# A three-stage decoder layer on one core: the first expert tile fixed to expert 0, its weights loaded and split in the stage before, w1 staged in two buffers

## The chip, the cores and the metric

One core of a Trainium2 chip runs the whole program. The metric is the device time of one execution in microseconds (us), as the median over several runs. Engines are named as in the profile: PE is TensorE (PEld its weight loads), DVE is VectorE, ACT is ScalarE, POOL is GpSimd, SP is SyncE, which here issues DMAs only.

## The reference

16 sequences of 256 tokens of width 256 pass through a self attention, a cross attention over a context of the same shape, and a mixture of 8 experts of which each token uses 2. Each of the three is followed by a residual sum and a layer norm. The change touches the end of the cross attention and the start of the experts:

```python
def _moe(x, Wr, br, W1, b1, W2, b2):            # x: 4096 rows of 256; W1: 8 x 256 x 1024; W2: 8 x 1024 x 256
    logits = xf @ Wr + br
    probs = jax.nn.softmax(logits, axis=-1)
    top_vals, top_idx = jax.lax.top_k(probs, 2)
    gates = top_vals / jnp.sum(top_vals, axis=-1, keepdims=True)
    h = jax.nn.gelu(jnp.einsum('td,edf->etf', xf, W1) + b1[:, None, :], approximate=False)
    y = jnp.einsum('etf,efd->etd', h, W2) + b2[:, None, :]
    w_te = jnp.sum(jax.nn.one_hot(top_idx, 8) * gates[..., None], axis=1)
    return jnp.einsum('te,etd->td', w_te, y)
x = _layernorm(x + _L0_attn_ref(...))
x = _layernorm(x + _L0_xattn_ref(ctx_1024, x, ...))
x = _layernorm(x + _L0_ffn_ref(x, ...))
```

## The kernel before, in words

The program has three phases, one after the other: `self_phase`, `cross_phase` (L1068) and `expert_phase` (L2020). Each is a block in which every engine has its own written-out program, and the engines meet through semaphores. Products are made to float32 precision from two parts of each operand: a "high" part (the value cast to float32r) and a "low" part (the value minus the high part). Three matmuls, high by high, high by low and low by high, stand for one product. So each weight tile that is loaded has to be cast (`..._hi`) and subtracted (`..._lo`) before TensorE may use it.

**The end of `cross_phase`.** The phase works through the 16 batches, and the last batch's output is finished after its loop: `residual_sum`, `x2_of` (L1618, the normalised rows x2), then on TensorE the transposes of x2 (L1824), on ScalarE their copy `take_x2_t` (L1463), the router's logits (L1815), and on VectorE `best_two` (L1665) and `list_places` (L1695), which choose each token's experts and its place in a list in DRAM. GpSimd writes the list with indirect DMAs (L1373). From the counts VectorE makes the plan of tiles (L1772 to L1789): 39 tiles of 256 list places, and for each its expert (`tile_expert`) and its first place (`tile_base`). `bound` holds 0, 256, 512, ...: expert e has a tile k if its count is greater than `bound[k]`.

**`expert_phase`.** Each tile goes through these steps:
- SyncE loads its list entries (`load_tokens`), w1 and w2 of its expert (512 KB halves, two each) and the two biases. Expert numbers and places are read from the plan by SyncE.
- GpSimd gathers the tile's 256 rows of x2 with two indirect DMAs (`gather`, L2244) and later scatters the results (`place_rows`).
- TensorE transposes the rows (`rows_transposed`, L2478, into `xt_bank`), makes the first product (L2491, 48 matmuls into four `h_bank`) and the second product (L2506, 48 matmuls into `y_bank`).
- ScalarE casts the transposed rows (`high_rows`, L2316) and w1 (`high_w1`, L2323), and makes the gelus and their high part (`gelus`, L2299).
- VectorE makes the low part of the rows (`low_rows`, L2372), of w1 (`low_w1`, L2390) and of the gelus (`low_hidden`, L2397), both parts of w2 (`high_w2` L2378, `low_w2` L2384), and adds the second bias (`take_y`).

w1 and w2 are staged in one buffer each (`w1_s`, `w2_s`). Their split parts lie in rings of three. So a load of w1 for tile t waits, half by half, until VectorE has split tile t-1's w1 out of the buffer, and the same holds for w2. SyncE's DMAs are issued in program order; one that waits holds back all behind it.

Every engine's program starts with the first tiles written out by hand and goes on with a `period` per tile: TensorE's is the first product of tile t+1, the transposes of tile t+2, the second product of tile t (L2520). ScalarE's is `high_w1(t+3)`, `gelus(t+1)`, `high_rows(t+2)` (L2331). VectorE's is `take_y(t-1)`, `low_w1(t+3)`, then the w2 split of tile t+2 and the low gelus of tile t+1 in turn, `low_rows(t+2)` (L2413). SyncE's first loads (L2186) are:

```python
            for n in range(RING):
                load_w1(Tile(0, n))
                load_b1(Tile(0, n))
                if n == 0:
                    sp.wait_ge(scattered.sem, scattered.at(B, scattered.per))
                    for k in range(RING):
                        load_tokens(Tile(0, k))
                load_w2(Tile(0, n))
                if n < 2:
                    load_b2(Tile(0, n))
```

The token loads wait for `scattered`: the list has to be in DRAM. After the last tile an output pass reads the scattered rows, weighs them by the gates, adds the residual and normalises.

Of the kernel before, what the change touches and what calls it, by code (L numbers as in the profile page):

```python
# [71 lines left out]
def decoder_layer(nc, x, ctx_in, mask, w_in_t, w_out_t, wq, wkv, wout, cols, rows, heads_rows, y_bias, wr,  # L72
# [5 lines left out]
    with stack:  # L78
# [18 lines left out]
        scattered = Signal(sem("scattered"), 16 * TC * TOP, 0)  # L97
        with ExitStack() as inner:
            def half(name, shape):
# [14 lines left out]
                       list_dram, ident, wq_s, wkv_s, wox, wr_s, col, row, pt[:, KC * INNER // N_KEYS:, :])  # L114
            cross_phase(nc, sem, passed, sig, ctx_in, mask, x1_dram[S:T + 2 * S, :], x2_dram, list_dram, ident, vx, pt, wq_s, wkv_s, wox, wr_s, col,
                        row, gates, counts, tile_base, tile_expert, slot_i, entry_i, scattered)
        expert_phase(nc, sem, passed, w1, b1, w2, b2, x2_dram, list_dram, out, ident, gates, tile_base, tile_expert, scattered)


def self_phase(nc, sem, passed, sig, x, w_in_t, w_out_t, wq, wkv, wout, wr, cols, rows, heads_rows, y_bias, x1_dram, list_dram,  # L120
               ident, wq_s, wkv_s, wox, wr_s, col, row, spare):
# [7 lines left out]
    with ExitStack() as stack:  # L129
# [11 lines left out]
        win_lo = sb("win_lo", [P, KC, 4 * D_EXP], F32R)  # L141
# [31 lines left out]
        q_t = sb("q_t", [P, EC, S])  # L173
        k_t = sb("k_t", [P, EC, S])
# [8 lines left out]
        q_parts = sb("q_parts", [P, HPC, EC, S], F32R)  # L183
        k_parts = sb("k_parts", [P, HPC, EC, S], F32R)
        v_a = sb("v_a", [P, TC, D_EXP])
        v_next = sb("v_next", [P, TC, D_EXP])
# [881 lines left out]
def cross_phase(nc, sem, passed, sig, ctx_in, mask, x1_dram, x2_dram, list_dram, ident, vx, pt, wq_s, wkv_s, wox, wr_s, col, row,  # L1068
                gates, counts, tile_base, tile_expert, slot_i, entry_i, scattered):
# [15 lines left out]
    with ExitStack() as stack:  # L1085
# [35 lines left out]
        ctx_raw = sb("ctx_raw", [P, TC, D])  # L1121
        x1_raw = sb("x1_raw", [P, TC, D])
        mask_raw = sb("mask_raw", [P, S // 4], I32)
        mask_add = sb("mask_add", [P, N_KEYS])
        zctx = sb("zctx", [P, TC, D])
        zlat = sb("zlat", [P, TC, D])
# [6 lines left out]
        wkv_lo = sb("wkv_lo", [P, KC, 2 * INNER], F32R)  # L1133
        wq_hi = sb("wq_hi", [P, KC, INNER], F32R)
        wq_lo = sb("wq_lo", [P, KC, INNER], F32R)
# [4 lines left out]
        whole = sb("whole", [P, WHOLES, 2 * S])  # L1140
# [81 lines left out]
        N_CONSTS, N_VCONSTS = 19, 4  # L1222
# [27 lines left out]
        def _(sp):  # L1250
# [32 lines left out]
            one_pass(B - 1, False)  # L1283
            sp.wait_ge(x2_ready.sem, x2_ready.at(B, 1))
# [3 lines left out]
            sp.wait_ge(x1_loaded.sem, x1_loaded.at(B - 1, 16))  # L1288
            sp.wait_ge(ctx_loaded.sem, ctx_loaded.at(B - 1, 16))
# [3 lines left out]
        def _(pool):  # L1293
# [14 lines left out]
            pool.wait_ge(consts, 14)  # L1308
            pool.tensor_copy(tile_no[:], tile_i[:]).then_inc(consts, 1)
            pool.tensor_copy(bound[:], bound_i[:]).then_inc(consts, 1)  # L1310
# [125 lines left out]
        def _(act):  # L1436
# [113 lines left out]
            take_values(B - 1, XC - 1)  # L1550
            take_x2_t(B)
# [4 lines left out]
        def _(dve):  # L1556
# [203 lines left out]
            for part in (residual_sum, x2_of, best_two, list_places):  # L1760
                part(B)
# [258 lines left out]
def expert_phase(nc, sem, passed, w1, b1, w2, b2, x2_dram, list_dram, out, ident, gates, tile_base, tile_expert, scattered):  # L2020
# [7 lines left out]
    with ExitStack() as stack:  # L2028
# [6 lines left out]
        def sig(name, per, start=None):  # L2035
# [8 lines left out]
        w1_s = sb("w1_s", [P, KC, F])  # L2044
        w2_s = sb("w2_s", [P, FC, D])
        w1_lo = [sb(f"w1_lo{i}", [P, KC, F], F32R) for i in range(RING)]
        w2_lo = [sb(f"w2_lo{i}", [P, FC, D], F32R) for i in range(RING)]
        b1_s = [sb(f"b1_s{i}", [P, FC]) for i in range(RING)]
        b2_s = [sb(f"b2_s{i}", [P, D]) for i in range(RING)]
        w1_hi = [sb(f"w1_hi{i}", [P, KC, F], F32R) for i in range(RING)]  # L2050
        w2_hi = [sb(f"w2_hi{i}", [P, FC, D], F32R) for i in range(RING)]
# [10 lines left out]
              for w in (w1_s, w2_s) for n in range(2)]  # L2062
# [16 lines left out]
        w1_loaded = [sig(f"w1_loaded{n}", 16, 0) for n in range(HALVES)]  # L2079
        w2_loaded = [sig(f"w2_loaded{n}", 16, 0) for n in range(HALVES)]  # L2080
# [20 lines left out]
        class Tile:  # L2101

            def __init__(self, r, n):
                self.r, self.n = r, n
                self.t, self.turn = r * (RING * H_RING) + n, r * H_RING + n // RING
                self.slot, self.half = n % RING, n % H_RING
                self.place, self.lap = n % (RING * H_RING), r + n // (RING * H_RING)
# [20 lines left out]
        def _(sp):  # L2128
# [57 lines left out]
            for n in range(RING):  # L2186
# [7 lines left out]
                if n < 2:  # L2194
                    load_b2(Tile(0, n))
# [383 lines left out]
```

## Time and profile before

| what | value |
|---|---|
| runs | 2494.71 us median of 3 (2494.22 to 2496.51) |
| the profiled execution | 2496.13 us, span 2494.4 us |
| PE busy | 2282.3 us (91%) |
| DVE, ACT, POOL busy | 1848.8 (74%), 1710.2 (69%), 1065.4 us (43%) |
| mean granted TensorE clock | 0.964 of full speed |
| DMA | 224.06 MB, mean 90 GB/s |

The page's picture of the span in 40 slices of 62.4 us shows the three phases by DMA: self attention 124 to 199 GB/s in the first nine slices, cross attention under 45, experts 177 to 242. Two slices stand out for TensorE, where cross attention ends and the experts begin:

```profile
PE   6899999994999999999999999999995499999990
PEclk9999999997999999999999999999997699999995
GB/s 199 141 132 127 130 132 132 133 139 44 18 18 8 10 17 18 9 9 17 18 18 9 9 17 18 13 5 17 18 9 9 177 227 237 242 228 235 242 201 210
```

Each digit of PE is the busy share of a slice in tenths (9 is 90% or more), PEclk the granted clock in tenths of full speed. The last slice is the output pass, in which TensorE has no work.

### The profile page before, as it was taken

To read this page: it belongs to the slowest core of one execution; us is meant where nothing else is said; L and a number is where in the kernel's file an instruction comes from. 1 tells how busy PE (TensorE), PEld (TensorE's weight loads), DVE (VectorE), ACT (ScalarE), POOL (GpSimd) and SP (SyncE) were. 2 spreads that over 40 slices of the span, in tenths; PEclk is the share of its full clock that TensorE was granted. 3 is DMA by queue.
4 is the path that set the end of the run, shared out by engine and by line. 5 is a ranking of instruction groups with operands and counts; after the bars stand their busy time and mean duration, and the time that the engine had idled before them with its cause. 6 is when DMAs were issued, how large, how long until landed. Compare 5 with 4: busy or idle time off the path is not lost. (4 is left out here: it accounts for less than half of the span.)

```text
span 2494.4 us, 61092 instructions
## 1 busy us (share of the span) xinstructions
PE 2282.3 (91%) x18072; PEld 1964.0 (79%) x18072; DVE 1848.8 (74%) x5340; ACT 1710.2 (69%) x4375; POOL 1065.4 (43%) x1098
## 2 busy tenths in 40 slices
PE   6899999994999999999999999999995499999990
PEld 5778887774888888788888888888874399999990
DVE  6888888885767777767777777767764478888866
ACT  5788888883676777677776777677763367667752
POOL 4455455445444434444343434444332244444434
PEclk9999999997999999999999999999997699999995
DMA  7655555561000000000000000000000577777766
GB/s 199 141 132 127 130 132 132 133 139 44 18 18 8 10 17 18 9 9 17 18 18 9 9 17 18 13 5 17 18 9 9 177 227 237 242 228 235 242 201 210
DMA packets 161003, 224.06 MB, mean 90 GB/s; under 512 B 33920, under 2 KB 127744, under 8 KB 160640
## 3 DMA queue, kind: packets, MB, share of 16 engines
q1 hardware_dynamic: 151008, 202.42, 29.0%
q0 software_dynamic: 9664, 20.53, 2.4%
q14 instruction: 79, 0.65, 0.1%
q8 instruction: 28, 0.46, 0.1%
q10 hardware_dynamic: 224, 0.00, 0.0%
HBM read 140.15 MB, written 24.01 MB: 66 GB/s over the span
## 5 line engine op out<-in xcount | busy, mean ns | idle before, releaser
L1453 ACT COPY x_pt<-x_work 128x512 f32<-128x512 f32 x512 | 263.0, 602 | 107.2 <-PE x_work L1925 107.2
L1350 POOL TENSOR_TENSOR x_ox_lo<-x_ox,x_ox_hi 128x256 fp32r<-128x256 f32 x129 | 127.2, 986 | 476.4 <-ACT x_ox_hi L1461 476.4
L501 ACT ACTIVATE prob<-prob,low 128x128 f32<-128x128 f32 (+1 forms) x512 | 229.3, 451 | 56.2 <-DVE low L728 56.0
L1941 PE MATMUL x_av<-x_pt,x_vx 128*64 128x256 f32 x2064 | 253.8, 388 | 1.9 <-ACT x_pt L1453 1.9
L1631 DVE COPY x_whole<-x_proj 128x512 f32<-128x512 f32 x192 | 132.4, 690 | 132.6 <-PE x_proj L1840 131.1
L1343 POOL TENSOR_TENSOR x_k_lo<-x_whole,x_k_hi 128x512 fp32r<-128x512 f32 x128 | 164.5, 1285 | 141.8 <-ACT x_k_hi L1494 136.1
L1941 PEld LDWEIGHTS x_av<-x_pt,x_vx 128*64 128x64 f32 x2064 | 138.7, 138 | 105.0 <-issue 50.6
L1447 ACT ACTIVATE wox<-wox,x_low 128x512 f32<-128x512 f32 x256 | 181.9, 712 | 52.8 <-DVE x_low L1651 52.8
L2310 ACT ACTIVATE h_t<-h_bank,b_s 128x256 f32<-128x256 f32 x312 | 130.8, 470 | 110.6 <-PE h_bank L2502 101.6
L2502 PE MATMUL h_bank<-xg_hi,w_hi 128*128 128x256 f32 x624 | 177.7, 285 | 23.8 <-DVE xg_lo L2375 22.2
L2261 POOL DMA_INDIRECT expert_rows<-y_s,tokens x78 | 100.7, 1291 | 229.6 <-DVE y_s L2410 211.6
L1651 DVE CUSTOM_DVE_ANT_0 wox<-x_work,x_mask_add 128x512 f32<-128x512 f32 x256 | 161.9, 688 | 30.0 <-PE x_work L1910 29.9
L2502 PE MATMUL h_bank<-xg_hi,w_lo 128*128 128x256 f32 x624 | 177.3, 284 | 0.0
L2502 PE MATMUL h_bank<-xg_lo,w_hi 128*128 128x256 f32 x624 | 177.2, 284 | 0.0
L2516 PE MATMUL y_bank<-w_hi,h_hi 128*128 128x256 f32 x624 | 176.7, 283 | 0.0
L2516 PE MATMUL y_bank<-w_lo,h_hi 128*128 128x256 f32 x624 | 175.2, 281 | 0.0
L2516 PE MATMUL y_bank<-w_hi,h_lo 128*128 128x256 f32 x624 | 174.7, 280 | 0.0
L1840 PE MATMUL x_proj<-x_keys_hi,x_wkv_hi 128*128 128x256 f32 x512 | 152.0, 297 | 6.7 <-POOL x_keys_lo L1329 5.7
L507 ACT COPY pt<-ptb 128x384 f32<-128x384 f32 x259 | 121.6, 470 | 35.4 <-PE ptb L953 35.3
L1840 PE MATMUL x_proj<-x_keys_hi,x_wkv_lo 128*128 128x256 f32 x512 | 145.5, 284 | 0.0
L1840 PE MATMUL x_proj<-x_keys_lo,x_wkv_hi 128*128 128x256 f32 x512 | 145.4, 284 | 0.0
L1447 ACT ACTIVATE x_more_probs<-x_more_probs,x_low 128x512 f32<-128x512 f32 x128 | 91.4, 715 | 76.4 <-DVE x_low L1651 76.4
(310 smaller groups left out, 8144.2 us busy)
## 6 DMA issues: line engine op xcount, KB each, us to landing
w_s<-w SPq DMA_DIRECT2D x156, 512.0 KB, 4.7
k_parts<-k_hi SPq DMA_DIRECT2D x128, 128.0 KB, 2.4
q_parts<-q_hi SPq DMA_DIRECT2D x128, 128.0 KB, 2.4
k_parts<-pos_parts SPq DMA_DIRECT2D x128, 64.0 KB, 2.4
k_parts<-k_lo SPq DMA_DIRECT2D x64, 128.0 KB, 2.4
q_parts<-q_lo SPq DMA_DIRECT2D x64, 128.0 KB, 2.4
w_s<-expert_rows SPq DMA_DIRECT2D x16, 512.0 KB, 4.8
b_s<-b SPq DMA_DIRECT2D x39, 128.0 KB, 3.0
```

Source lines behind the costliest of these rows:

```text
L501: ins = nc.scalar.activation(s, s, ACT.Exp, bias=low[:, u, c:c + 1], scale=-1.0, accum_out=den[:, u, c:c + 1])
L1343: pool.tensor_tensor(part_of(n, q_lo, k_lo), whole_of(n), part_of(n, q_hi, k_hi).bitcast(F32), ALU.subtract).then_inc(low_ready.sem, 1)
L1350: pool.tensor_tensor(ox_lo[:, m % 2, :], ox[:, m % 2, :], ox_hi[:, m % 2, :].bitcast(F32), ALU.subtract).then_inc(ox_ready.sem, 1)
L1447: nc.scalar.activation(slot, slot, ACT.Exp, bias=low[:, u:u + 1], scale=-1.0, accum_out=den[:, u:u + 1]).then_inc(exp_ready.sem, 1)
L1453: nc.scalar.copy(pt[:, PT_AT + u % QUAD, :], work[u % QUAD][:, :]).then_inc(pt_taken.sem, 1)
L1631: taken(dve.tensor_copy(whole[:, n % WHOLES, :], proj[f % 2][:, :]), f)
L1651: dve.tensor_tensor_reduce(prob_slot(u), work[u % QUAD][:, :], mask_add[:, :], -X_SCALE, 3.0e38, ALU.add, ALU.min, low[:, u:u + 1]).then_i ...
L1840: ins = matmul(out, lhs(i, k), rhs(j, k), start=(k == 0 and i + j == 0), stop=(k == KC - 1 and i == 1))
L1941: ins = matmul(av[DH_X * o:DH_X * (o + 1), 0:S], vx[:, n, DH_X * h:DH_X * (h + 1)], pt[:, u:u + 3:2, n * P:(n + 1) * P], start=(n == 0), s ...
L2310: ins = nc.scalar.activation(h_t[m % 2][:, n, :], h_bank[m][:, n * SLOTS:(n + 1) * SLOTS], ACT.Gelu, bias=b1_s[i][:, f:f + 1])
L2502: ins = matmul(h_bank[m][:, n * SLOTS:(n + 1) * SLOTS], w[a][:, k, f * P:(f + 1) * P], xs[z][:, k, :], start=(k == 0 and a + z == 0), stop ...
L2516: ins = matmul(y_bank[i][:, c * D:(c + 1) * D], h[a][:, f, c * P:(c + 1) * P], w[z][:, f, :], start=(f == 0 and a + z == 0), stop=(f == FC ...
```

## The change

- **Tile 0 is always of expert 0.** `bound[0]` becomes -1 for every expert, so an expert has its first tile even if no token chose it, and tile 0 is expert 0's. Its weights are therefore known before the routing.
- **Tile 0's weights are loaded and split in `cross_phase`.** SyncE loads w1 and w2 of expert 0 (one DMA of 1 MB, two of 512 KB) after the loads and the x2 store of the last pass and after the last value projection is made (`proj_filled`). ScalarE casts all four halves after its last attention copy, ahead of `take_x2_t`; VectorE subtracts all four between `x2_of` and `best_two`. Four buffers of the three phases share memory for this (`shared`, three pieces): the staging buffers lie where ctx_raw, x1_raw, zctx, zlat and whole were, the split parts where wkv_lo, wq_hi and wq_lo were.
- **w1 is staged in two buffers** (`w1_s[0]`, `w1_s[1]`, by tile number). A load of w1 is one DMA of 1 MB, waits for the split of tile t-2, and is asked for in the period of tile t-5 and no longer t-4. ScalarE waits once for the whole.
- **The first tiles' loads and splits stand in another order.** SyncE loads w1 of tile 1 first, then the tokens, then waits until the gathers of tiles 0 and 1 have landed before it issues w2 of tile 1 and the rest. ScalarE and VectorE have no weights of tile 0 in `expert_phase`.

```diff
+        shared = [keep(f"shared{n}", [P, 4 * INNER], F32R if n else F32)[:] for n in range(3)]
...
+        w1_views = [a.rearrange("p (k f) -> p k f", k=KC) for a in (
+            shared[0][:, 0:KC * F], shared[1][:, 0:KC * F], shared[1][:, KC * F:2 * KC * F])]
+        w2_views = [a.rearrange("p (k d) -> p k d", k=FC) for a in (
+            shared[0][:, KC * F:2 * KC * F], shared[2][:, 0:FC * D], shared[2][:, FC * D:2 * FC * D])]
...
@@ cross_phase, SyncE
             one_pass(B - 1, False)
+            sp.wait_ge(x1_loaded.sem, x1_loaded.at(B - 1, 16))
+            sp.wait_ge(ctx_loaded.sem, ctx_loaded.at(B - 1, 16))
+            sp.wait_ge(proj_filled.sem, proj_filled.at(B - 1, V1[-1] + 1))
+            sp.dma_start(w1_s, w1[0].rearrange("(k p) f -> p k f", p=P)).then_inc(w1_loaded[0].sem, 16)
+            for n, part in enumerate(w2_part):
+                sp.dma_start(w2_s[:, part, :], w2[0].rearrange("(k p) d -> p k d", p=P)[:, part, :]).then_inc(w2_loaded[n].sem, 16)
             sp.wait_ge(x2_ready.sem, x2_ready.at(B, 1))
...
@@ cross_phase, GpSimd
+            pool.memset(bound[:, 0:1], -1.0).then_inc(consts, 1)
...
-            pool.tensor_copy(bound[:], bound_i[:]).then_inc(consts, 1)
+            pool.tensor_copy(bound[:, 1:], bound_i[:, 1:]).then_inc(consts, 1)
...
@@ cross_phase, ScalarE
             take_values(B - 1, XC - 1)
+            act.wait_ge(w1_loaded[0].sem, w1_loaded[0].at(0, 16))
+            for part in w1_part:
+                nc.scalar.copy(w1_hi[:, part, :], w1_s[:, part, :]).then_inc(w1_hi_ready.sem, 1)
+            for n, part in enumerate(w2_part):
+                act.wait_ge(w2_loaded[n].sem, w2_loaded[n].at(0, 16))
+                nc.scalar.copy(w2_hi[:, part, :], w2_s[:, part, :]).then_inc(w2_hi_ready.sem, 1)
             take_x2_t(B)
...
@@ cross_phase, VectorE
-            for part in (residual_sum, x2_of, best_two, list_places):
-                part(B)
+            residual_sum(B)
+            x2_of(B)
+            for n, part in enumerate(w1_part):
+                dve.wait_ge(w1_hi_ready.sem, w1_hi_ready.at(0, n + 1))
+                dve.tensor_tensor(w1_lo[:, part, :], w1_s[:, part, :], w1_hi[:, part, :].bitcast(F32), ALU.subtract).then_inc(w1_split.sem, 1)
+            for n, part in enumerate(w2_part):
...
+            best_two(B)
+            list_places(B)
...
@@ expert_phase, SyncE
             def load_w1(tile):
...
-                for n, part in enumerate(w1_half):
-                    pass_wait(w1_split, w1_split.at(t - 1, n + 1))
-                    sp.dma_start(w1_s[:, part, :], w1[e].rearrange("(k p) f -> p k f", p=P)[:, part, :]).then_inc(w1_loaded[n].sem, 16)
+                pass_wait(w1_split, w1_split.at(t - H_RING, HALVES))
+                sp.dma_start(w1_s[q][:], w1[e].rearrange("(k p) f -> p k f", p=P)).then_inc(w1_loaded[q].sem, 16)
...
-                if tile.ahead(4).exists():
-                    load_w1(tile.ahead(4))
+                if tile.ahead(5).exists():
+                    load_w1(tile.ahead(5))
...
+            load_w1(Tile(0, 1))
+            load_b1(Tile(0, 0))
+            sp.wait_ge(scattered.sem, scattered.at(B, scattered.per))
+            for k in range(RING):
+                load_tokens(Tile(0, k))
+            load_b2(Tile(0, 0))
+            load_b1(Tile(0, 1))
+            for i in range(2):
+                sp.wait_ge(gathered[i].sem, gathered[i].at(0, gathered[i].per))
+            load_w2(Tile(0, 1))
+            load_w1(Tile(0, 2))
+            load_b2(Tile(0, 1))
+            load_b1(Tile(0, 2))
+            load_w1(Tile(0, 3))
+            load_tokens(Tile(0, 3))
+            load_w2(Tile(0, 2))
+            load_w1(Tile(0, 4))
...
@@ expert_phase, ScalarE
-            high_w1(Tile(0, 0))
+            high_w1(Tile(0, 1))
             high_rows(Tile(0, 0))
-            high_w1(Tile(0, 1))
             gelus(Tile(0, 0))
...
@@ expert_phase, VectorE
-            low_w1(Tile(0, 0))
+            low_w1(Tile(0, 1))
             low_rows(Tile(0, 0))
-            low_w1(Tile(0, 1))
             for m in range(FC // 2):
-                (high_w2, low_w2)[m % 2](Tile(0, 0), m // 2)
                 low_hidden(Tile(0, 0), m)
```

**SyncE, the first loads of `expert_phase`.** Before (the number after a name is its buffer; each load of w1 or w2 is two DMAs of a half):

```order
L2149 DMA w1_s<-w1 128x1024
...
L2156 DMA b1_s0<-b1 128x8
...
L2141 DMA tokens2<-expert_list 128x4
...
L2164 DMA w2_s<-w2 128x4x256
...
L2171 DMA b2_s0<-b2 128x256
...
L2149 DMA w1_s<-w1 128x1024
```

Now (`shared0` holds `w1_s[0]` and `w2_s`, `w1_s1` is the second buffer of w1):

```order
L2173 DMA w1_s1<-w1 128x2x1024
...
L2166 DMA tokens2<-expert_list 128x4
...
L2195 DMA b2_s0<-b2 128x256
...
L2180 DMA b1_s1<-b1 128x8
...
L2188 DMA shared0<-w2 128x4x256
...
L2173 DMA shared0<-w1 128x2x1024
...
L2195 DMA b2_s1<-b2 128x256
...
L2180 DMA b1_s2<-b1 128x8
...
L2173 DMA w1_s1<-w1 128x2x1024
...
L2166 DMA tokens3<-expert_list 128x4
...
L2188 DMA shared0<-w2 128x4x256
```

The w1 of tile 3 (the last `w1_s1`) has moved ahead of the w2 of tile 2, and no w2 or w1 stands between the tokens and the wait for the gathers.

**VectorE, from the last x2 to the low gelus of tile 0.** Before:

```order
L1593 TENSOR_SCALAR x_x2<-x_x1_again,x_mv,x_rstd 128x256 x2
L1668 TENSOR_TENSOR x_logit<-x_proj0,row 128x16
...
L2394 TENSOR_TENSOR w1_lo0<-w1_s,w1_hi0 128x1024 x2
L2375 TENSOR_TENSOR xg_lo0<-xt_bank,xg_hi0 128x512
L2394 TENSOR_TENSOR w1_lo1<-w1_s,w1_hi1 128x1024 x2
L2382 CAST w2_hi0<-w2_s 128x1024
L2401 TENSOR_TENSOR h_lo0<-h_t0,h_hi0 128x512
L2387 TENSOR_TENSOR w2_lo0<-w2_s,w2_hi0 128x1024
```

Now (`shared1` holds both parts of w1 of tile 0, `shared2` those of its w2):

```order
L1611 TENSOR_SCALAR x_x2<-x_x1_again,x_mv,x_rstd 128x256 x2
L1782 TENSOR_TENSOR shared1<-shared0,shared1 128x1024 x2
L1785 TENSOR_TENSOR shared2<-shared0,shared2 128x1024 x2
L1686 TENSOR_TENSOR x_logit<-x_proj0,row 128x16
...
L2422 TENSOR_TENSOR w1_lo1<-w1_s1,w1_hi1 128x1024 x2
L2403 TENSOR_TENSOR xg_lo0<-xt_bank,xg_hi0 128x512
L2429 TENSOR_TENSOR h_lo0<-h_t0,h_hi0 128x512
L2429 TENSOR_TENSOR h_lo0<-h_t1,h_hi0 128x512
```

Tile 0's subtractions have moved ahead of the logits, and its low gelus follow one another with no w2 between them.

## Rows read from the trace of the kernel before

**Rows 1.** The chain that ended last: start us, us, engine, tile, line.

```profile
2001.01 0.44 PE xt_bank L2484 x4
2001.45 5.66 PE y_bank L2516 x48
2007.11 5.63 PE h_bank L2502 x48
```

**Rows 2.** Waits of 2007 to 2423: total us, times, longest us.

```profile
ACT w_hi L2329 <- DMA w_s<-w: 21.0, 21, 4.3
...
DVE y_s L2410 <- PE y_bank L2516: 75.6, 35, 3.0
...
DVE w_hi L2382 <- DMA w_s<-w: 1.2, 2, 1.0
```

**Rows 3.** Timeline of PE: start us, us, instruction, [idle before <-releaser].

```profile
1946.38 1.12 PE L2484 MATMUL xt_bank<-ident,xg 128*128 128x128 f32 x4 [23.98 <-DMA xg<-x_rows,tokens]
...
1960.87 0.57 PE L2502 MATMUL h_bank<-xg_hi,w_hi 128*128 128x256 f32 x1 [3.52 <-DVE xg_lo L2375]
...
1967.90 0.60 PE L2484 MATMUL xt_bank<-ident,xg 128*128 128x128 f32 x4
...
1992.83 0.58 PE L2502 MATMUL h_bank<-xg_hi,w_hi 128*128 128x256 f32 x1 [18.67 <-DVE xg_lo L2375]
```

**Rows 4.** Timeline of POOL, the two halves of tile 0's gather.

```profile
1937.54 1.92 POOL L2252 DMA_INDIRECT xg<-x_rows,tokens  x1 [8.22 <-DMA tokens<-expert_list]
1939.76 0.95 POOL L2252 DMA_INDIRECT xg<-x_rows,tokens  x1 [0.30 <-issue]
```

**Rows 5.** Timeline of SP: DMA issues.

```profile
1858.27 0.46 SPq L1280 DMA_DIRECT2D x_rows<-x_x  x1
...
1928.88 0.90 SPq L2149 DMA_DIRECT2D w_s<-w  x2
...
1937.95 0.95 SPq L2164 DMA_DIRECT2D w_s<-w  x2
1939.72 0.34 SPq L2171 DMA_DIRECT2D b_s<-b  x1
...
1978.09 0.93 SPq L2149 DMA_DIRECT2D w_s<-w  x2
```

**Rows 6.** The gathered rows `xg`, all 78 DMAs.

```profile
DMA to landing us min/median/max: 3.0/5.5/7.7
```

**Rows 7.** Timeline of DVE, end of the cross phase and first tiles.

```profile
1918.20 0.17 DVE L1668 TENSOR_TENSOR x_logit<-x_proj,row 128x16 f32<-128x16 f32 x1 [4.83 <-PE x_proj L1815]
...
1936.09 2.50 DVE L2394 TENSOR_TENSOR w_lo<-w_s,w_hi 128x1024 fp32r<-128x1024 f32 x2 [8.55 <-ACT w_hi L2329]
...
1959.45 0.69 DVE L2401 TENSOR_TENSOR h_lo<-h_t,h_hi 128x512 fp32r<-128x512 f32 x1
...
1974.34 1.23 DVE L2387 TENSOR_TENSOR w_lo<-w_s,w_hi 128x1024 fp32r<-128x1024 f32 x1
1983.70 2.47 DVE L2394 TENSOR_TENSOR w_lo<-w_s,w_hi 128x1024 fp32r<-128x1024 f32 x2 [8.13 <-ACT w_hi L2329]
...
1992.01 0.68 DVE L2375 TENSOR_TENSOR xg_lo<-xt_bank,xg_hi 128x512 fp32r<-128x512 f32 x1
```

**Rows 8.** Timeline of ACT, the same two places.

```profile
1914.64 0.58 ACT L1465 COPY x_x_t<-x_proj 128x512 f32<-128x512 f32 x1 [7.27 <-PE x_proj L1824]
...
1936.29 1.05 ACT L2329 CAST w_hi<-w_s 128x1024 fp32r<-128x1024 f32 x1 [0.23 <-DMA w_s<-w]
...
1958.28 0.62 ACT L2314 CAST h_hi<-h_t 128x512 fp32r<-128x512 f32 x1
```

**Rows 9.** Windows: busy us (count) by engine, PEclk, DMA share, GB/s.

```profile
1940.00:1946.00 6.00, 0.00 (x0) 0.00 (x0) 0.00 (x0) 0.00 (x0) 4.50 (x5) 0.50 0.86 278
...
1958.00:1964.00 6.00, 3.13 (x15) 3.14 (x16) 2.74 (x4) 1.35 (x3) 0.00 (x0) 0.72 0.75 203
...
1988.00:1994.00 6.00, 1.17 (x5) 1.18 (x6) 6.00 (x9) 4.82 (x9) 0.24 (x1) 0.50 0.87 232
```

More of the change, by code:

```diff
@@ L172, in self_phase @@
         pos_parts = sb("pos_parts", [64, S], F32R)
-        q_t = sb("q_t", [P, EC, S])
-        k_t = sb("k_t", [P, EC, S])
+        q_t, k_t = (shared[0][:, n * EC * S:(n + 1) * EC * S].rearrange("p (e s) -> p e s", e=EC) for n in range(2))
         k_prev = sb("k_prev", [P, EC, S + 1])
@@ L1132, in cross_phase @@
         wkv_hi = sb("wkv_hi", [P, KC, 2 * INNER], F32R)
-        wkv_lo = sb("wkv_lo", [P, KC, 2 * INNER], F32R)
-        wq_hi = sb("wq_hi", [P, KC, INNER], F32R)
-        wq_lo = sb("wq_lo", [P, KC, INNER], F32R)
+        wkv_lo = shared[1].rearrange("p (k n) -> p k n", k=KC)
+        wq_hi, wq_lo = (shared[2][:, n * KC * INNER:(n + 1) * KC * INNER].rearrange("p (k n) -> p k n", k=KC) for n in range(2))
+        w1, (w1_s, w1_hi, w1_lo), w1_loaded, w1_hi_ready, w1_split = w1_tile
+        w2, (w2_s, w2_hi, w2_lo), w2_loaded, w2_hi_ready, w2_split = w2_tile
+        w1_part, w2_part = ([slice(n * size // 2, (n + 1) * size // 2) for n in range(2)] for size in (KC, FC))
         q_hi = sb("q_hi", [P, XC, S], F32R)
         q_lo = sb("q_lo", [P, XC, S], F32R)
-        whole = sb("whole", [P, WHOLES, 2 * S])
+        whole = shared[0][:, 4 * TC * D:4 * TC * D + WHOLES * 2 * S].rearrange("p (w s) -> p w s", w=WHOLES)
         k_hi = sb("k_hi", [P, XC, N_KEYS], F32R)
@@ L2017, in _, with expert_phase @@
                     skip(B, f)
[L2020 removed]
+def expert_phase(nc, sem, passed, w1_tile, b1, w2_tile, b2, x2_dram, list_dram, out, ident, gates, tile_base, tile_expert, scattered):
     y_dram = nc.dram_tensor("expert_rows", (Y_ROWS + JUNK, D), F32).ap()
@@ L2061, in expert_phase @@
         yb = [w[:].rearrange("p a z -> p (a z)")[:, n * TC * TOP * D:(n + 1) * TC * TOP * D].rearrange("p (c j d) -> p c j d", c=TC, j=TOP)
-              for w in (w1_s, w2_s) for n in range(2)]
+              for w in (w1_s[0], w2_s) for n in range(2)]
         xb = [sb(f"xb{q}", [P, TC, D]) for q in range(BLOCKS)]
@@ L2323, in high_w1 @@
             def high_w1(tile):
-                t, i = tile.t, tile.slot
+                t, i, q = tile.t, tile.slot, tile.half
                 act.wait_ge(h_filled.sem, h_filled.at(t - RING, FC // 2))
-                for n, part in enumerate(w1_half):
-                    act.wait_ge(w1_loaded[n].sem, w1_loaded[n].at(t, 16))
-                    nc.scalar.copy(w1_hi[i][:, part, :], w1_s[:, part, :]).then_inc(w1_hi_ready.sem, 1)
+                act.wait_ge(w1_loaded[q].sem, w1_loaded[q].at(tile.half_turn, 16))
+                for part in w1_half:
+                    nc.scalar.copy(w1_hi[i][:, part, :], w1_s[q][:, part, :]).then_inc(w1_hi_ready.sem, 1)
             def period(tile):
@@ L2393, in low_w1 @@
                     dve.wait_ge(w1_hi_ready.sem, w1_hi_ready.at(t, n + 1))
-                    dve.tensor_tensor(w1_lo[i][:, part, :], w1_s[:, part, :], w1_hi[i][:, part, :].bitcast(F32),
+                    dve.tensor_tensor(w1_lo[i][:, part, :], w1_s[tile.half][:, part, :], w1_hi[i][:, part, :].bitcast(F32),
                                       ALU.subtract).then_inc(w1_split.sem, 1)
```

68 lines of the change are left out of this document (28 added, 40 removed).

## The prediction

> **What bounds the kernel now.** I read the chain of waits first. From 2001 us on it is TensorE alone: transposes 0.44, second product 5.66, first product 5.63, so 11.73 us a tile up to the last one [rows 1]. In that stretch (2007 to 2423) no other engine is late for it: VectorE idles before 35 of its periods for 75.6 us, 2.2 each, until the previous second product is done, and ScalarE waits 21.0 us for weights, which holds up nobody [rows 2]. So an edit to the loads pays nothing there. The time lies before it: TensorE waits 23.98 us for the rows of tile 0 and 18.67 us for the third first product [rows 3].
>
> The first wait ends with the gather of tile 0. GpSimd issues its second half at 1939.76 [rows 4] and TensorE goes on at 1946.38 [rows 3], 6.6 us later, while SyncE has started to load w2 of tile 0 at 1937.95 [rows 5]. Over all 78 gathers the time to landing is 3.0 to 7.7 us [rows 6].
>
> The second wait ends with xg_lo of tile 2, given by VectorE at 1992.01 [rows 7]. It is the end of a queue. ScalarE's program has the high part of w1 of tile 3 ahead of tile 1's gelus, and that w1 is issued only at 1978.09 [rows 5]: SyncE had to get past the w2 loads of tile 2, which wait until VectorE has split tile 1's w2 out of the one staging buffer (the second half from 1974.34), and VectorE meets w1 of tile 3 at 1983.70 [rows 7], though tile 1's first product had begun at 1960.87 [rows 3].
>
> **The change, part by part.** I write R for the start of tile 0's transposes, 1946.38 now.
>
> *End of the last cross batch.* Added: three loads, four ScalarE casts, four VectorE subtractions. SyncE issues the loads behind the x2 store of 1858.27; a megabyte issued at 1928.88 [rows 5] let ScalarE make its second cast at 1936.29 [rows 8], 7.4 us, so two are in by 1874. ScalarE has no work for 7.27 us before 1914.64, and four casts of 1.05 are 4.2 [rows 8]. VectorE has none for 4.83 us before 1918.20, and four subtractions, at 2.47 to 2.50 a pair, are 4.9 to 5.0 [rows 7]. Routing starts 0.1 to 0.2 us late; I take **0.1** lost (0 to 0.4). The cover is ScalarE's wait: loads that came after 1907.4 would hold back the transposed rows and with them all of routing, us for us; it is 33 us wide.
>
> *Gather of tile 0.* SyncE now has only w1 of tile 1 ahead of the token loads, and holds all further w1 and w2 back until the first two gathers have landed. One cost goes up. The gather issue of 1937.54 took 1.92 us, the next one 0.95 [rows 4]; it ended 0.87 after the pair of subtractions that VectorE ran from 1936.09 to 1938.59 [rows 7]. So it waits for VectorE. Now w1 of tile 1 is one transfer, cast from 1936.3 on and subtracted from 1937.3 to 1939.7, 1.1 us later, and the second half goes out at 1940.8. The Trainium skill, page "SBUF — State Buffer", section "SBUF: two separate sides", states this as a lock on a port pair that VectorE and GpSimd share, kept for a whole instruction, so that GpSimd's descriptors wait; these rows agree, and by that rule the later splits speak against the change. Landing: 3.0 us at best [rows 6]; I take 3.3, as other gathers run beside it. R = 1944.1, gain **2.3**. Bounds: 6.6 again, a loss of 1.0; or no waiting for VectorE and 3.0, a gain of 3.6.
>
> *Tiles 0 and 1.* VectorE has no w2 of tile 0 to split between the low parts of h. The last of these starts at 1959.45 [rows 7], though ScalarE gave its input at 1958.90 [rows 8]. First product of tile 1 at R + 13.9 and not R + 14.5: gain **0.6** (0 to 0.7). It takes 7.0 us [rows 3]; transposes and tile 0's second product follow to R + 27.0.
>
> *The third first product.* This is the large term. SyncE goes on when the second gather has landed, near R + 2.4; w2 of tile 1 goes out at R + 3.2, w1 of tile 2 at R + 4.9 (1.77 us from a w2 load to the next one, as from 1937.95 to 1939.72 [rows 5]), w1 of tile 3 at R + 8.4. Rate: 278 GB/s with DMA at 0.86 [rows 9]. Up to the end of w1 of tile 2 there are 2.1 MB of weights and 0.26 MB of the third gather: 8.4 us, and some 2 for start and landing: R + 13.5. ScalarE comes free at R + 13.0 and casts; VectorE starts at R + 14.6. Its queue from there: w1 of tile 2 (2.4 us); w2 of tile 1 (two casts of 0.7, two subtractions of 1.2: 3.8); then w1 of tile 3, w2 of tile 2, tile 1's low h and xg_lo of tile 2, which took from 1983.70 to 1992.69, 9.0 us, with all inputs at hand [rows 7]. Sum 15.2: R + 29.8. The waits inside it hardly bite: w2 of tile 2 is issued as tile 1's halves are split (R + 18.7, R + 20.6) and needed at R + 23.2 and R + 27; w1 of tile 3, 3.7 us of data behind w1 of tile 2, lets the gelus of tile 1 start near R + 19.5. First product of tile 2 at R + 30.0 against R + 46.45 now: gain 16.45, of which 0.6 is counted, so **15.9**. TensorE still stalls 3 us. Bounds: at R + 27 nothing stalls (3 more); at the 203 GB/s of 1958 to 1964 [rows 9], w1 of tile 2 lands 3.3 us later and each half of w2 about 1, and the product starts near R + 35 (5 less).
>
> *Clock.* After 18.67 us of rest the product of tile 2 took 8.2 us (1992.83 to 2001.01) [rows 1, 3]; after 3.52 us that of tile 1 took 7.0 [rows 3]. The granted clock was 0.72 in 1958 to 1964 and 0.50 in 1988 to 1994 [rows 9]; 0.5 is 1.2 GHz. With a 3 us stall I take the second: gain **1.2** (0 with the long form, 2.5 at full clock).
>
> *Steady stretch.* w1 has two buffers and is asked for a tile earlier, which should end ScalarE's 21 us of waiting; TensorE does not wait for those: 0. w1 as one transfer is issued after both halves are split, 1.2 us later than its first half now, and w2 behind it lands about as much later; VectorE's 2.2 us cover that. That tile 0 is always expert 0's costs nothing: all 39 tiles run anyway.
>
> **Sum:** 2.3 + 0.6 + 15.9 + 1.2 - 0.1 = 19.9 us. The profiled execution took 2496.13 (its span 2494.4), so 2476.2; it lies 1.4 above the median of the runs, 2494.71, so a median of 2474.8: I say **2475.0**. A measurement of this kernel tells about 0.2% (5 us) from no change.
>
> **Rivals.**
> *No stall left* (0.13). Gathers and weights land as fast as in the best rows, and TensorE runs on from R + 27 at full clock: 3 and 1.3 us more, 2470.7. For it: the gathers of 3.0 us. Against it: VectorE's queue of 15 us, which no faster transfer shortens.
> *Weights late* (0.15). The slow window holds and the gather lands no sooner: 5 and 3.3 us less, 2483. For it: 1 KB rows of w2 were moving in that window and will be again. Against it: the gathers now have the DMA almost to themselves.
> *Only the first wait moves* (0.03). The stall stays because ScalarE meets w1 of tile 3 late again; 2.8 us gained, 2492. Against it: that load no longer stands behind any w2 split.
> *Slower* (0.03): the period grows. The place is VectorE's wait for w2, whose load now queues behind a whole w1. If w2 comes later than the slack allows, all 37 later periods are longer; from 19.9 / 37 = 0.54 us each the kernel is slower, and at 0.8 (29.6 lost, 19.9 won) it is 2504. Against it: in the stretch VectorE waited for w2 only twice, 1.2 us in all [rows 2].
> *Routing late* (0.02): loads in only after 1907; at 5 us late, 2480.
>
> **How the numbers follow.** The forecast, with stalls of 1 to 6 us, has 0.64 and its own range 2472 to 2479.5. The range reaches down to 2469 for the case without a stall and up to 2483 for late weights. Faster by over 0.2%: 0.64 + 0.13 + 0.15 + 0.02 = 0.94; within 0.2%: the first wait alone, 0.03; slower: 0.03.
>
> **What would show it.** Right: first transposes near 1944; 2 to 5 us of waiting before the third first product; tile 0's low h directly behind each cast; the new casts from 1907.5, the subtractions from 1913.4 and routing from 1918.2 to 1918.4; 11.73 us a tile after that. Wrong: the gather's second half still takes over 6 us, the third first product starts later than R + 35, the new casts wait for weights, or later periods exceed 11.73.

## The result and the profile after

The changed kernel took 2467.51 us (median of 4 runs, 2465.68 to 2467.68) against 2494.97 for the kernel before: ratio 0.9887, 95% interval 0.987 to 0.9905. It is faster by 27.5 us where I had forecast some 20, and the time lies below the range of 2469 to 2483.

The profiled execution took 2467.38, its span is 2465.6, which is 28.8 less than before. TensorE's timeline (start, us, instruction, idle before it and what ended that) shows where the two waits of [rows 3] went:

```profile
1939.91 1.11 PE L2510 MATMUL xt_bank<-ident,xg 128*128 128x128 f32 x4 [20.41 <-DMA xg<-x_rows,tokens]
...
1953.89 0.41 PE L2528 MATMUL h_bank<-xg_hi,w_hi 128*128 128x256 f32 x1 [2.93 <-DVE xg_lo L2403]
...
1969.04 0.38 PE L2528 MATMUL h_bank<-xg_hi,w_hi 128*128 128x256 f32 x1 [1.83 <-DVE xg_lo L2403]
```

R is 1939.91 (1946.38 before). Tile 1's first product starts at R + 14.0, the third first product at R + 29.1, after 1.83 us of idle in place of 18.67. VectorE's row of the logits, right behind the four new subtractions, still waits 0.29 us for TensorE, so they do not hold routing up. VectorE's next weights are w1 of tile 1:

```profile
1915.30 0.17 DVE L1686 TENSOR_TENSOR x_logit<-x_proj,row 128x16 f32<-128x16 f32 x1 [0.29 <-PE x_proj L1841]
...
1934.79 2.36 DVE L2422 TENSOR_TENSOR w_lo<-w_s,w_hi 128x1024 fp32r<-128x1024 f32 x2 [10.15 <-ACT w_hi L2358]
```

GpSimd's two issues of tile 0's gather answer to [rows 4]. The first is as long as before, and ends 0.87 us after the first of the two subtractions:

```profile
1934.94 1.94 POOL L2281 DMA_INDIRECT xg<-x_rows,tokens  x1 [8.51 <-DMA tokens<-expert_list]
1937.18 0.95 POOL L2281 DMA_INDIRECT xg<-x_rows,tokens  x1 [0.30 <-issue]
```

The chain of waits (start, us, what) from SyncE's issue of w1 of tile 2 to the third first product, of which five of its pieces are shown here, is the queue of VectorE that the prediction added up:

```profile
1945.14 7.13 DMA shared<-w
...
1952.92 0.95 ACT w_hi L2358
...
1962.33 0.69 DVE w_hi L2410
...
1968.30 0.61 DVE xg_lo L2403
...
1969.04 5.89 PE h_bank L2528 x48
```

VectorE begins the queue at 1953.89 and ends it at 1968.9: 15.0 us (15.2 predicted). The product of tile 2 then takes 5.89 us, and the windows (length, PE busy, PEclk, DMA share, GB/s) say why: the granted clock stayed at full speed, 1.00, over the 1.83 us of rest and the product behind it. Where tile 1's product runs, after 2.93 us of rest, its mean was 0.72:

```profile
1952.00:1958.00 6.00, 4.11 (x22) 0.72 0.45 166
1964.00:1970.00 6.00, 4.17 (x37) 1.00 0.95 335
1970.00:1976.00 6.00, 6.00 (x54) 1.00 1.02 258
```

The surprise is in the steady stretch. In [rows 1] every second product takes 5.66. Now one in three takes 5.46, that of slot 0 (the place in the rings of three whose weights lie in the shared pieces), and the periods are 11.52, 11.72 and 11.75 in turn:

```profile
2103.81 5.46 PE y_bank L2542 x48
2109.27 5.63 PE h_bank L2528 x48
...
2115.33 5.66 PE y_bank L2542 x48
...
2127.08 5.65 PE y_bank L2542 x48
...
2138.80 5.46 PE y_bank L2542 x48
```

Cross attention is faster too, though the change adds no work there before the last batch and only moves buffers. From one store of x2 rows to the next a batch took 79.99 us before (first two rows), and takes 79.80 now:

```profile
979.71 0.40 SPq L1280 DMA_DIRECT2D x_rows<-x_x  x1
1059.70 0.40 SPq L1280 DMA_DIRECT2D x_rows<-x_x  x1
980.14 0.40 SPq L1287 DMA_DIRECT2D x_rows<-x_x  x1
1059.94 0.40 SPq L1287 DMA_DIRECT2D x_rows<-x_x  x1
```

To see all of the 28.8 us I cut both traces at the same events: SyncE's first and last store of x1 rows, its last store in the loop of x2 rows, R, the third and the fourth first product, the end of the last second product. "Places" is the first experiment below.

| stretch, us | before | places alone | after |
|---|---|---|---|
| start to first store of x1 | 82.53 | 79.51 | 83.60 |
| to the last store of x1 (self) | 502.44 | 503.34 | 503.32 |
| to the last x2 store in the loop (cross) | 1273.30 | 1269.31 | 1269.72 |
| to R | 88.11 | 86.57 | 83.27 |
| to the third first product | 46.45 | 45.63 | 29.13 |
| to the fourth | 14.11 | 14.39 | 11.82 |
| to the end of the last second product | 427.93 | 425.94 | 425.28 |
| output pass | 59.49 | 59.59 | 59.47 |

The first row is noise: over the twelve traces of whole kernels here it lies between 79.5 and 84.6, while the self passes behind it agree within 0.3 for one placement. The stretch to R lies between 82.6 and 83.9 in the traces that keep the change's first loads and items, so a difference of less than 1 us there, from one trace each, says little. Runs of one kernel spread by more than the first row (some 2488 to 2497 for before), and with one trace of each kernel the rest of that spread is not accounted for.

### The profile page after: what moved, and what is told of

It reads as the page before. It is cut to its first block and busy times, and to the rows that moved or that the text cites. A ratio compares the mean times of both kernels' runs of the same rounds, so it can differ in the third digit from the quotient of the medians.

```text
span 2465.6 us, 60923 instructions
## 1 busy us (share of the span) xinstructions
PE 2274.7 (92%) x18072; PEld 1955.6 (79%) x18072; DVE 1847.2 (75%) x5338; ACT 1711.7 (69%) x4377; POOL 1063.5 (43%) x1099
## 5 line engine op out<-in xcount | busy, mean ns | idle before, releaser
L1866 PE MATMUL x_proj<-x_keys_hi,shared 128*128 128x256 f32 x1024 | 243.6, 282 | 1.1 <-DVE shared L1649 1.1
L1649 DVE COPY shared<-x_proj 128x512 f32<-128x512 f32 x192 | 132.3, 689 | 128.0 <-PE x_proj L1866 126.6
L1355 POOL TENSOR_TENSOR x_k_lo<-shared,x_k_hi 128x512 fp32r<-128x512 f32 x128 | 164.6, 1286 | 140.4 <-ACT x_k_hi L1506 134.7
L1866 PEld LDWEIGHTS x_proj<-x_keys_hi,shared 128*128 128x128 f32 x1024 | 179.3, 190 | 1.2 <-DVE shared L1649 1.2
L953 PE MATMUL score<-k_parts,shared 128*128 128x256 f32 x512 | 129.0, 334 | 11.4 <-DVE low L736 9.7
L961 PE MATMUL ptb<-ident,prob 128*128 128x128 f32 x774 | 128.0, 274 | 8.9 <-ACT pt L515 8.9
L1506 ACT CAST x_k_hi<-shared 128x512 fp32r<-128x512 f32 x128 | 81.0, 633 | 77.5 <-DVE shared L1649 77.5
L914 PE MATMUL proj<-xn_hi,win_hi 128*128 128x256 f32 x384 | 113.0, 294 | 17.5 <-DVE shared L681 15.8
L1936 PE MATMUL x_work<-x_k_hi,x_q_hi 64*128 64x512 f32 x512 | 116.0, 448 | 6.9 <-PEq L1981 4.0
```

The lines of the kernel that those rows point to most:

```text
L953: ins = matmul(score[u % 2][:, c * S:(c + 1) * S], q_parts[:, g, m, c * P:(c + 1) * P], k_parts[:, g, m, :], start=True, stop=True)
L1355: pool.tensor_tensor(part_of(n, q_lo, k_lo), whole_of(n), part_of(n, q_hi, k_hi).bitcast(F32), ALU.subtract).then_inc(low_ready.sem, 1)
L1649: taken(dve.tensor_copy(whole[:, n % WHOLES, :], proj[f % 2][:, :]), f)
L1866: ins = matmul(out, lhs(i, k), rhs(j, k), start=(k == 0 and i + j == 0), stop=(k == KC - 1 and i == 1))
```

## The experiments

Ratios are to the kernel before on the same chip; addresses are byte offsets in a partition.

**Places alone.** The kernel before with every tile where the change puts it, and nothing moved in time:

```diff
+        shared = [keep(f"shared{n}", [P, 4 * INNER], F32R if n else F32)[:] for n in range(3)]
...
-        w1_s = sb("w1_s", [P, KC, F])
-        w2_s = sb("w2_s", [P, FC, D])
...
+        (w1_s, w1_hi0, w1_lo0), (w2_s, w2_hi0, w2_lo0) = w1_views, w2_views
+        sb("w1_s1", [P, KC, F])
```

> The kernel before with the change's placement alone: every tile stands at the address it has after the change (three shared pieces of 16 KB, the second staging tile for w1 allocated but unused), and no load, split, wait or order is changed. Theory (what my sum left out is the price of the places): the batch period of cross attention falls from 79.98 to 79.80 us, the self passes get 0.1 us longer each from 33.27, every third tile period of the expert phase falls from 11.73 to 11.52, and the whole is some 5 us shorter than before (2487 to 2491 beside 2495). Rival (run to run, or what the new order of loads does to the steady stretch): the periods are those of before and the time is that of before within 1 us.

Measured: 2489.51 (2485.71 to 2493.15, 11 runs), ratio 0.9983, 0.9973 to 0.9992. The table has its stretches: cross 4.0 shorter, to R 1.5, steady 2.0, self 0.9 longer. Batch period 79.80 and the short second product are there, without any of the change's loads:

```profile
2110.02 5.65 PE y_bank L2515 x48
...
2121.73 5.46 PE y_bank L2515 x48
...
2133.26 5.66 PE y_bank L2515 x48
```

The rival falls: placement alone is worth 4.5 us by the medians, and 7 by the two traces behind their first store.

**Operands at chosen addresses.** TensorE alone makes rows of equal products, one pair of addresses for each row. The stationary operand of a product is the one that the weight load (PEld) brings in, the moving one is the other:

```diff
+            for n, (m, s) in enumerate(q := [(20480 + 1024 * (i % 8), 147520 + 512 * (i % 16)) for i in range(36)]): matmul(bank[0][:, 0:256], at(s, 128), at(m, 256), start=(n == 0), stop=(n == len(q) - 1))
```

> Only matrix products between operands at chosen addresses, 24 to 48 in a row for each of 46 pairs of addresses; it computes nothing of the reference and writes a constant. Theory (the time of a product in a row depends on where its moving and its stationary operand begin): rows with the addresses of tile slot 0 after the change start every 113 ns, rows with those of before every 117 to 118 ns, and the grid of offsets shows which operand and which offset does it. Rival (the difference comes from what else runs beside the products, such as the splits or transfers): all rows of 256 columns start at one interval.

Measured from start to start behind the first few products of a row, 256 columns, by the offset of the moving operand from the stationary one within 256 bytes: 0: 119.8 to 120.0 ns in all 11 rows of that kind, in low, middle and high addresses; 128: 118.6; 64 or 192: 113.3 or 117.8; odd multiples of 32: 117.8 to 119.8. With 512 columns it is another order: some 227 ns at 0, 229 at 64, 233 at 192. So the offset alone, with nothing running beside, makes differences of the size that the kernels show. One expectation missed: slot 0's second product took 117.8 here and 113 in its kernel, its first product 113.3 here and 117.5 there.

**The same in the order of the expert phase**, first product, transposes, second product, three times for each of 20 placements:

> TensorE alone, in the order of the expert phase: a first product (48 matmuls), four transposes, a second product (48), three times for each of 20 placements of the operands; it computes nothing of the reference and writes a constant. Theory (the interval is set by where the two operands of a product stand to each other, and by how the row is entered): pairs that stand equal within 128 bytes take 120 ns each, 5.75 us a product; pairs 64 bytes apart take either 113 or 118 (5.45 or 5.66), the same one each time for the same order of rows; the addresses of tile slot 0 of the changed kernel give 5.53 and 5.41 to 5.46 as in its trace. Rival (the interval follows from the residues alone): one interval for each placement, and slot 0's first and second product, which are both 64 bytes apart, take the same.

Its chain (one row per product of 48; the lines tell the placements apart):

```profile
73.10 5.75 PE bank L64 x48
78.86 5.66 PE bank L65 x48
84.95 5.48 PE bank L67 x48
90.43 5.44 PE bank L68 x48
...
124.94 5.69 PE bank L77 x48
...
172.10 5.65 PE bank L89 x48
```

L64 is offset 0, L65 to L68 offset 192 (the product enters slow at 5.66, then stays fast at 5.44), L77 offset 128, L89 offset 64. Equal offsets take 5.75, 128 bytes apart 5.70, 64 or 192 apart either 5.44 or 5.66, whichever the row settles into. The rival falls with it: one placement gives two times. So does the theory's "the same one each time": with slot 0's addresses the first product took 5.65 us, then 5.45 and 5.44, the second 5.47 twice, then 5.66:

```profile
606.60 5.65 PE bank L200 x48
...
618.16 5.45 PE bank L203 x48
...
635.40 5.66 PE bank L208 x48
```

What picks one of the two was not found.

**64 bytes of padding in the changed kernel:**

```diff
+        sb("pad", [P, 16])
         tokens = [sb(f"tokens{k}", [P, SC * ENTRY], I32) for k in range(T_RING)]
```

> The changed kernel with 64 bytes left empty ahead of the gathered tokens, so that the rows and the hidden values of the expert phase stand 64 bytes further, at the same offset within 256 bytes as the high halves of w1 and w2 of tile slots 1 and 2, and 128 bytes off those of slot 0; nothing else is changed. Theory (the placement of the two operands sets the interval: equal within 256 bytes 120 ns, 128 bytes apart 118.7): the period of slot 0 rises from 11.52 to some 11.85, those of slots 1 and 2 to 11.8 to 11.95, all phases ahead of the expert phase stay, and the time is 5 to 12 us longer than the changed kernel's 2467.5. Rival (what sped up slot 0 and the cross batches was being in shared pieces, or in the low addresses, and not the offsets): the periods stay at 11.72, 11.75 and 11.52.

Measured: 2470.61 (2470.32 to 2472.95), ratio 0.991, 0.9893 to 0.9927; from R to the last product 470.4 in place of 466.2, all ahead of it unchanged. Slot 0's second product, 5.46, is now 5.69:

```profile
2103.69 5.69 PE y_bank L2543 x48
...
2115.47 5.66 PE y_bank L2543 x48
```

The rival falls, and for slot 0 the theory holds in kind: its weights stay in the shared pieces, only the offset changed, to 128, and its period is 11.78 in place of 11.52. For slots 1 and 2 it missed. Their high halves now stand at equal offsets, but their periods rose only from 11.75 to 11.79 and from 11.72 to 11.75, and their products take 5.65 to 5.66 us where a row of equal offsets alone takes 5.75. In a product of the kernel only two of the three pairs are equal, and how different pairs in one row add up was not measured. So the loss is 4 us and not 5 to 12.

**The gather's issue.** VectorE's first two items exchanged:

```diff
-            low_w1(Tile(0, 1))
             low_rows(Tile(0, 0))
+            low_w1(Tile(0, 1))
```

> The changed kernel with VectorE's first two items of the expert phase exchanged: the subtraction of tile 0's rows first, then the two of w1 of tile 1, so that no subtraction runs while GpSimd issues the first gather. Theory (the issue was lengthened by the first of the two subtractions, and got in between them): the first gather issue takes 0.95 us in place of 1.94, the transposes of tile 0 start about 1.0 us sooner, and the first product of tile 1 is no later than before. So about 1 us faster than the changed kernel, some 2466.5. Rival (the issue is long for another reason, or the second subtraction is late for tile 1): the issue stays near 1.94, or the idle time before tile 1's product grows from 2.93 and eats the gain.

Measured: 2466.76 (2466.12 to 2469.14), ratio 0.9891, 0.9876 to 0.9906. GpSimd's rows:

```profile
1934.76 0.99 POOL L2281 DMA_INDIRECT xg<-x_rows,tokens  x1 [7.80 <-DMA tokens<-expert_list]
1936.05 0.95 POOL L2281 DMA_INDIRECT xg<-x_rows,tokens  x1 [0.30 <-issue]
```

The step is right: 0.99 in place of 1.94, and R comes 82.1 after the last store in place of 83.3. But the time shows nothing of it: the fourth first product waits 1.77 us, since a half of tile 3's w2 took 11.0 us to land (6.6 in the changed kernel). The gain went into the next late load:

```profile
1967.55 11.00 DMA shared<-w
...
1982.41 5.92 PE h_bank L2528 x48
```

**VectorE's queue before the third first product**, shortened by the w2 of tile 2 in one period:

```diff
-                    if tile.ahead(2).exists():
+                    if tile.ahead(2).exists() and not late:
                         (high_w2, low_w2)[m % 2](tile.ahead(2), m // 2)
...
+                for m in range(FC // 2):
+                    if late:
+                        (high_w2, low_w2)[m % 2](tile.ahead(2), m // 2)
```

> The changed kernel with, in tile 0's period alone, the four copies and splits of w2 of tile 2 after the split of tile 2's rows in VectorE's order. Theory (the 1.83 us of idle before the third first product is VectorE's queue): that idle time goes, the product starts right behind the second product of tile 0, and the time falls by about 1.8 us, to some 2465.7. Rival (the gelus of tile 1 on ScalarE hold the rows, or the clock falls again): less than 1 us, with an idle time that remains before that product.

Measured: 2468.17 (2466.69 to 2471.58), ratio 0.9895, 0.988 to 0.9911. The third first product starts at R + 27.3 with no idle time, as expected, and the time is no shorter. The staging tile of w2 is free later, tile 3's w2 lands later, and the fourth first product waits 4.23 us and takes 8.20 at the low clock:

```profile
1969.84 8.56 DMA shared<-w
...
1982.26 8.20 PE h_bank L2532 x48
```

**The second staging tile out of use** (a load of w1 waits for tile t-1's splits):

```diff
-                pass_wait(w1_split, w1_split.at(t - H_RING, HALVES))
+                pass_wait(w1_split, w1_split.at(t - 1, HALVES))
```

> The changed kernel with w1's second staging tile unused in effect: the load of a tile's w1 waits for the splits of the tile before it, not of the one before that. Theory (the second staging tile is what brought the third first product forward, beside the preload): the load of w1 of tile 3 waits for the splits at 1956, lands some 8 us later, ScalarE's casts of it hold the gelus of tile 1, and the third first product starts some 8 us later than R+29.1, at the low clock: 2475 to 2480 us. Rival (the preload alone brought it): the third first product stays at R+29 to R+31, and the time is within 2 us of the changed kernel's 2467.5.

Measured: 2655.74, ratio 1.065, 1.0633 to 1.0668. Both missed: the third first product moves only 2.7 us, to R + 31.8, but then every tile takes some 17 us, as SyncE's order has w2 of tile t+3 behind the w1 of tile t+5, which now waits for the splits of tile t+4 (SyncE stands 254 us for VectorE's splits of w1). In this order of loads the second tile is a condition; its own share at the third product is 2.7.

**No wait for the gathers** ahead of w2 of tile 1:

```diff
-            for i in range(2):
-                sp.wait_ge(gathered[i].sem, gathered[i].at(0, gathered[i].per))
             load_w2(Tile(0, 1))
```

> The changed kernel without SyncE's wait for the first two gathers ahead of the loads of w2 of tile 1 and w1 of tile 2. Theory (the wait keeps the 2 MB off the queues while the gather of tile 0 is under way): the loads go out some 7 us sooner, the gather of tile 0 lands 5.5 us or more after its issue in place of 2.7, R moves back by 3 us or more, and as VectorE's queue holds the third first product anyway, the time is 1 to 4 us longer than the changed kernel's 2467.5. Rival (the gather is not hit): R stays, the third first product starts up to 1.8 us sooner, and the time is 1 to 2 us shorter.

Measured: 2468.92 (2465.57 to 2471.4), ratio 0.9906, 0.989 to 0.9923: within the noise. From the gather's second issue to R it took 4.3 us in place of 2.7, so the wait buys 1.5 us and not 3; the tokens landed earlier in that execution, which hid it. The third first product stays at R + 29.0, though its weights were asked for 7 us sooner: VectorE's queue holds it, as argued.

**No preload**, the rest of the change kept:

```diff
-            sp.dma_start(w1_s, w1[0].rearrange("(k p) f -> p k f", p=P)).then_inc(w1_loaded[0].sem, 16)
...
+            load_w1(Tile(0, 0))
             load_w1(Tile(0, 1))
...
+            load_w2(Tile(0, 0))
             load_w2(Tile(0, 1))
```

> The changed kernel without the preload: tile 0's w1 and w2 are loaded, cast and subtracted in the expert phase, w1 ahead of tile 1's, w2 ahead of tile 1's behind the wait for the gathers; places, the rule on expert 0, the second staging tile and the rest of the order stay. Theory (the 17 us at the third first product come from the preload and the new order together, the preload giving about half): two megabytes now stand ahead of the token loads, R comes 1 to 3 us later after the last store than the changed kernel's 83.3, and VectorE's queue is longer by tile 0's w2 (3.8 us) and waits for tile 1's w2, which cannot be loaded before that: the third first product at R+34 to R+39, in all 7 to 13 us slower, 2474 to 2481 us. Rival (the new order and the second staging tile brought it all): the third first product stays within 2 us of R+29.1 and only R moves: 2468 to 2471.

Measured: 2479.26 (2476.33 to 2480.36), ratio 0.9939, 0.9922 to 0.9955. R comes 84.2 after the last store (0.9 later) and the third first product at R + 38.3:

```profile
1980.44 0.58 PE L2518 MATMUL h_bank<-xg_hi,w_hi 128*128 128x256 f32 x1 [9.20 <-DVE xg_lo L2391]
```

Of the 17.3 us that this product came forward, the preload gave 9.1 in this order of loads. Of the other 8.2, 0.8 came with the places alone by the table, and the rest with the order and the second staging tile together.

**Better places.** 96 bytes ahead of `w1_s1` and 160 ahead of `b1_s` in the expert phase, then 64 ahead of wkv_hi (192 behind it) in cross as well, then the exchange of the gather experiment too:

```diff
+        sb("pad_ahead", [P, 24])
         w1_s = [w1_s0, sb("w1_s1", [P, KC, F])]
...
+        sb("pad_keys", [P, 16])
         wkv_hi = sb("wkv_hi", [P, KC, 2 * INNER], F32R)
```

> The changed kernel with 96 bytes left empty ahead of w1's second staging tile and 160 ahead of the biases, so that the low halves of w1 and w2 of slots 1 and 2 stand 64 bytes off the rows and the hidden values, as all other pairs of the expert phase do already; nothing else is changed. Theory (pairs 64 bytes apart take 113 or 118 ns each, by how the row is entered): the periods of slots 1 and 2, 11.72 and 11.75, stay within 0.05 or fall by 0.2 or 0.4, slot 0's may change by 0.2 either way, and the time is between that of the changed kernel and 13 us less. Rival (offsets of 32 bytes cost nothing and the split pieces matter by where they lie): no period changes by more than 0.03.

> The kernel with the two pads in the expert phase, and 64 bytes left empty between the keys and the high half of wkv in cross attention (and 192 behind it), so that keys and wkv_hi no longer stand at one offset within 128 bytes. Theory (equal offsets cost 120 ns where 64 apart cost 113 or 118): of the products of 256 columns those with wkv_hi get 2 to 6 ns shorter, 64 of them a batch, the batch period falls from 79.80 by 0.1 to 0.4 us, and the cross phase by 2 to 6 us; the products of 512 columns between the same two may lose 1 ns each of that. Rival (the cross batches are held by other work): the period stays 79.80.

> The kernel with the pads in the expert and the cross phase, and VectorE's first two items of the expert phase exchanged as in the kernel that subtracts tile 0's rows first. Theory: the gather's first issue takes 0.95 us and the transposes of tile 0 start 0.7 to 1.2 us sooner after the last store of rows, which the time shows unless the load of w2 of tile 3 comes late again. Rival: the time is that of the kernel without the exchange, within 1 us.

Measured: 2466.32 (ratio 0.9894, 0.9876 to 0.9911), 2462.16 (0.9874, 0.9858 to 0.9891), 2460.99 (0.9868, 0.9849 to 0.9887). The first pads give 1.4 us from R to the last product: slot 1's first product falls from 5.62 to 5.46, slot 2's rises from 5.63 to 5.65, so that rival falls. The cross pad brings a batch from 79.80 to 79.50 us, by SyncE's stores in the kernel with both pads:

```profile
978.14 0.40 SPq L1289 DMA_DIRECT2D x_rows<-x_x  x1
1057.64 0.40 SPq L1289 DMA_DIRECT2D x_rows<-x_x  x1
```

so cross is 5.4 us shorter (1264.3). The exchange again gave 0.6 us at R and lost it at the fourth first product (R + 42.6 for R + 41.3). The last kernel has the lowest median of all, but its interval overlaps that of the changed kernel; what the traces show is the 5.4 in cross and the 1.4 behind R.

## Why the prediction missed

The step that failed is the part on the change's memory: I treated the shared pieces as a device of the preload and gave the moved operands no term at all, and for the **steady stretch** I wrote 0. The runs show a gain there and in cross that no load or wait makes. By the table, before to after: self -0.9, cross +3.6, the places' part of the way to R +1.5, steady +2.65 (twelve rounds of three tiles by 0.19, and two longer periods in the trace before): **6.9 us** of the 8.9 that the spans have over my 19.9. Without them the median would have been some 2474, inside the range. No row of the trace before prices an address, so the size could not be had from it; but I did not name it as an unknown either, and the range had no room for it. The rest of that step held: w1 and w2 are late for nobody, and ScalarE's 21.0 us of waiting [rows 2] are gone and paid nothing.

The other steps, in order:

- **Routing**, 0.1 lost: with the places alone VectorE's logits come 58.4 us after the last store, here 58.7, so 0.3 by one trace each, inside my bounds. The cover was wider than I wrote: four casts of 1.05 fill 4.2 of ScalarE's 7.27 us, and behind them it still waited 3.48.
- **Gather**, 2.3 predicted. R came 4.84 us sooner after the last store, less 1.54 for places: 3.3, where gather and routing together had 2.2, so 1.1 too small. I had the issue wait for both subtractions; it got in after the first, 0.5 us sooner, and the landing took 2.7 and not 3.3. My upper bound, 3.6 for "no waiting", still held the wait of the trace before: the first issue took 1.92 us there and 0.99 in the gather experiment. The Trainium skill, page "SBUF — State Buffer", section "SBUF: two separate sides", has a lock on the port pair that VectorE and GpSimd share, held for one whole instruction, by a VectorE instruction with two SBUF inputs only against a GpSimd instruction that reads SBUF. The trace agrees as far as the issue waits, 1.94 us beside a subtraction and 0.99 without one, and one instruction is what I stretched to a pair. It does not agree the other way: the issue's last 0.87 us ran beside the second subtraction, and the pair took 2.36 us, as long as the pair of 1953.89 with no issue beside it.
- **Tiles 0 and 1**, 0.6: measured 0.5.
- **Third first product**, 15.9: R + 29.1 for R + 30.0, so 16.8 (0.8 of it with the places alone). The mechanism is right, VectorE's queue of 15.0 us; it began at R + 14.0 and not R + 14.6.
- **Clock**, 1.2: measured 2.3 (14.11 to 11.82). After 1.83 us of rest the clock was still granted in full and the product took 5.89 us, where I had assumed 3 us of rest and the 7.0 us of tile 1's product before.

Together these are 3.0 too small (1.1 - 0.1 + 0.9 + 1.1, routing counted with the gather); places give 6.9, and the start of the profiled execution takes 1.1 back: 8.8 of the 8.9. The rival without a stall (2470.7) lies nearer to the measured time than the forecast, but by luck: TensorE did stall, for 1.83 us.

## What to carry to other kernels

When a change moves tiles in memory, list the addresses of the two operands of every heavy matmul before and after, within 256 bytes: it costs nothing, and here the places were worth a quarter of the gain by the traces. A stall at the start of a pipeline is often the first of several: two edits that removed 1.2 and 1.8 us of it were given back one or two tiles later, by the next load through a single staging tile. Compare traces from event to event; the start alone varied by 5 us.

## What the runs showed of the hardware

**The offset between a matmul's two operands changes its interval.** With 256 columns of float32r and a new stationary operand each time, the interval is 120 ns at equal offsets within 256 bytes, 118.6 at 128, and 113.3 or 117.8 at 64 and 192, with nothing else running; the two states of the last case hold over whole products. The Trainium skill, page "TensorE: Matmul & The Clock Gate", section "Back-to-back issue gap", has 262 cycles (109 ns at 2.4 GHz) for a lone matmul of 256 columns, and says that in a stream of weight loads and matmuls both together set the spacing. The measured 113.3 lies 4% above that lone figure, and 120 10%. In the kernels not every row follows from its offsets (the padding of 64 bytes), and what picks 113.3 or 117.8 is open.

**Half a weight tile can take 11 us to land** when SyncE has asked for the next tiles' weights ahead of it (the row of 1967.55); the same half, asked for in the same order, landed in 6.6 us in the changed kernel and in 10.5 in the last kernel, which has the exchange too. Why it differs was not settled.
